# A four-stage language-model tower on one core: zero filling spread over a loop, divisions placed later, and the pattern stage handed over two token tiles at a time

## What was changed

The zeros are now stored in 64 pieces of 992 rows (124 partitions of 4 KB), one issued by GpSimd at the head of each unit of the first attention's loop, in place of 16 stores ahead of it. In the tower, an attention division is issued on DVE ahead of the last choosing round of its step and not behind the first. In the pattern stage the two tiles of a pair are written to two halves of x3: one gelu of 512 columns for a pair, one copy of two aggregates, and one output sum of two tiles; TensorE waits for the hand-over of the pair before, not of the tile before.

```diff
-            for c in range(G):
-                pool.dma_start(scr["xs"][c * SLOTS:(c + 1) * SLOTS, :]..., zeros[:, :]).then_inc(rows_zeroed, 16)
             with pool.Fori(0, NP) as hp:
                 wait_apart(pool, cst, r_ready, hp * NIB)
                 with pool.Fori(0, U) as g:
+                    pool.dma_start(scr["xs"][ds((hp * U + g) * ZR, ZR), :]..., zeros[:, :]).then_inc(rows_zeroed, 16)
...
             def process_acts(f, t):
-                pe.wait_ge(sm["f_practed"], ONE + f * QT + t)
+                pe.wait_ge(sm["f_practed"], ONE + f * 2 + t // 2)
-                    last = mm(x3[:, 0:N_PR], ch_t[:, col(c)], w_pr_t[:, c, :], ...)
+                    last = mm(x3[:, (t % 2) * N_PR:(t % 2 + 1) * N_PR], ch_t[:, col(c)], w_pr_t[:, c, :], ...)
...
             def aggregate(f, a, t):
-                pe.wait_ge(sm["f_aggc"], ONE + f * QT + t)
+                pe.wait_ge(sm["f_aggc"], ONE + f * 2 + t // 2)
-                    last = mm(x3[0:D_PV, 0:P], ...)
+                    last = mm(x3[0:D_PV, col(t % 2)], ...)
...
             def output_acts(f, a, t):
-                pe.wait_ge(sm["f_aggc"], ONE + f * QT + t + 1)
+                pe.wait_ge(sm["f_aggc"], ONE + f * 2 + t // 2 + 1)
...
             def outputs(f, t):
-                pe.wait_ge(sm["f_res"], ONE + f * QT + t)
+                pe.wait_ge(sm["f_res"], ONE + f * 2 + t // 2)
-                    last = mm(x3[:, 0:P], ...)
+                    last = mm(x3[:, col(t % 2)], ...)
...
-                def aggregate(t):
-                    act.wait_ge(sm["f_agg"], ONE + f * QT + t + 1)
-                    nc.scalar.copy(agg_t[:, t % 2, :], x3[0:D_PV, 0:P]).then_inc(sm["f_aggc"], 1)
+                def aggregates(t1):
+                    act.wait_ge(sm["f_agg"], ONE + f * QT + t1 + 1)
+                    act.wait_ge(sm["f_oact"], ONE + f * QT + t1 - 1)
+                    nc.scalar.copy(agg_t[:, :, :].rearrange("p b n -> p (b n)"), x3[0:D_PV, 0:2 * P]).then_inc(sm["f_aggc"], 1)
...
                 for t in S2.get(s, ()):
                     turn_chosen(0, t, N_IN)
-                    act.wait_ge(sm["f_pr"], ONE + f * QT + t + 1)
-                    nc.scalar.activation(pacts[:, t, :], x3[:, 0:N_PR], ACT.Gelu).then_inc(sm["f_practed"], 1)
+                if s in S2:
+                    t0, t1 = S2[s]
+                    act.wait_ge(sm["f_pr"], ONE + f * QT + t1 + 1)
+                    nc.scalar.activation(pacts[:, t0:t1 + 1, :]..., x3[:, :], ACT.Gelu).then_inc(sm["f_practed"], 1)
...
                     turn_chosen(1, t0, N_PR)
-                    aggregate(t0)
                     if s == OUT - 1 and a is not None:
                         heads_silu(a)
                     turn_chosen(1, t1, N_PR)
-                    aggregate(t1)
+                    aggregates(t1)
                     output_act(t0)
                     output_act(t1)
...
-            def finish(f, t):
-                v.wait_ge(sm["f_out"], ONE + f * QT + t + 1)
-                tt(h_out[:, t, :], x3[:, 0:P], tile(f, t), ALU.add).then_inc(sm["f_res"], 1)
+            def finish(f, t0, t1):
+                v.wait_ge(sm["f_out"], ONE + f * QT + t1 + 1)
+                tt(h_out[:, t0:t1 + 1, :], x3[:, 0:2 * P]..., h1[:, ds(f * QT + t0, 2), :], ALU.add).then_inc(sm["f_res"], 1)
...
-                        if SC + 2 <= s < SC + 6:
-                            attn_divide(a, s - SC - 2)
                     if f is not None:
-                        for i, n in todo[1:]:
+                        for i, n in todo[1:-1]:
                             choose(f, i, n)
+                    if a is not None and SC + 2 <= s < SC + 6:
+                        attn_divide(a, s - SC - 2)
+                    if f is not None and len(todo) > 1:
+                        choose(f, *todo[-1])
...
-                        finish(f, S4[s][0])
-                    if f is not None and s in S4:
-                        finish(f, S4[s][1])
+                        finish(f, *S4[s])
```

More of the change, by code:

```diff
@@ L282, in attention0_phase @@
         o_t = sb("o_t", [P, SEQ, P])
-        zeros = sb("zeros", [P, SLOTS])
+        ZR = G * SLOTS // (NP * G)
+        zeros = sb("zeros", [ZR // 8, 8 * P])
         zeros_set = sem("zeros_set")
@@ L532, in _ @@
             pool.wait_ge(zeros_set, ONE + 1)
-            for c in range(G):
-                pool.dma_start(scr["xs"][c * SLOTS:(c + 1) * SLOTS, :].rearrange("(p r) n -> p (r n)", p=P),
-                               zeros[:, :]).then_inc(rows_zeroed, 16)
             with pool.Fori(0, NP) as hp:
@@ L539, in _ @@
                 with pool.Fori(0, U) as g:
+                    pool.dma_start(scr["xs"][ds((hp * U + g) * ZR, ZR), :].rearrange("(p r) n -> p (r n)", r=8),
+                                   zeros[:, :]).then_inc(rows_zeroed, 16)
                     for h in range(2):
@@ L542, in _ @@
                         nc.gpsimd.tensor_copy(p_t[:, h, ds(g * QT, QT), :], p_now[:, h]).then_inc(t_kept, 1)
-            pool.wait_ge(rows_zeroed, 16 * G)
+            pool.wait_ge(rows_zeroed, 16 * NP * G)
         @block.vector
@@ L1206, in store @@
             def store(f):
-                sp.wait_ge(sm["f_res"], ONE + f * QT + QT)
+                sp.wait_ge(sm["f_res"], ONE + f * 2 + 2)
                 sp.dma_start(out[ds(f * QT, QT), :, :].rearrange("t p n -> p t n"),
@@ L1472, in attn_values @@
                 if u == 0 and (not isinstance(a, int) or a >= 1):
-                    pe.wait_ge(sm["f_practed"], ONE + (a - 1) * QT + QT)
+                    pe.wait_ge(sm["f_practed"], ONE + (a - 1) * 2 + 2)
                 if u % 2 == 0:
@@ L1523, in process_acts @@
                 pe.wait_ge(sm["f_ctc"], ONE + f * (3 * QT) + t + 1)
-                pe.wait_ge(sm["f_res"], ONE + f * QT)
-                pe.wait_ge(sm["f_practed"], ONE + f * QT + t)
+                pe.wait_ge(sm["f_res"], ONE + f * 2)
+                pe.wait_ge(sm["f_practed"], ONE + f * 2 + t // 2)
                 for c in range(N_IN // P):
-                    last = mm(x3[:, 0:N_PR], ch_t[:, col(c)], w_pr_t[:, c, :], start=(c == 0), stop=(c == N_IN // P - 1))
+                    last = mm(x3[:, (t % 2) * N_PR:(t % 2 + 1) * N_PR], ch_t[:, col(c)], w_pr_t[:, c, :], start=(c == 0), stop=(c == N_IN // P - 1))
                 last.then_inc(sm["f_pr"], 1)
@@ L1534, in aggregate @@
                 pe.wait_ge(sm["f_ctc"], ONE + f * (3 * QT) + QT + t + 1)
-                pe.wait_ge(sm["f_practed"], ONE + f * QT + QT)
-                pe.wait_ge(sm["f_aggc"], ONE + f * QT + t)
+                pe.wait_ge(sm["f_practed"], ONE + f * 2 + 2)
+                pe.wait_ge(sm["f_aggc"], ONE + f * 2 + t // 2)
                 for c in range(N_PR // P):
-                    last = mm(x3[0:D_PV, 0:P], w_val[:, c, :], ch_t[:, col(c)], start=(c == 0), stop=(c == N_PR // P - 1))
+                    last = mm(x3[0:D_PV, col(t % 2)], w_val[:, c, :], ch_t[:, col(c)], start=(c == 0), stop=(c == N_PR // P - 1))
                 last.then_inc(sm["f_agg"], 1)
@@ L1555, in outputs @@
                 pe.wait_ge(sm["f_ctc"], ONE + f * (3 * QT) + 2 * QT + t + 1)
-                pe.wait_ge(sm["f_aggc"], ONE + f * QT + QT)
-                pe.wait_ge(sm["f_res"], ONE + f * QT + t)
+                pe.wait_ge(sm["f_aggc"], ONE + f * 2 + 2)
+                pe.wait_ge(sm["f_res"], ONE + f * 2 + t // 2)
                 for c in range(N_OUT // P):
-                    last = mm(x3[:, 0:P], ch_t[:, col(c)], w_out[:, c, :], start=(c == 0), stop=(c == N_OUT // P - 1))
+                    last = mm(x3[:, col(t % 2)], ch_t[:, col(c)], w_out[:, c, :], start=(c == 0), stop=(c == N_OUT // P - 1))
                 last.then_inc(sm["f_out"], 1)
@@ L1804, in patterns @@
                     turn_chosen(0, t, N_IN)
-                    act.wait_ge(sm["f_pr"], ONE + f * QT + t + 1)
-                    nc.scalar.activation(pacts[:, t, :], x3[:, 0:N_PR], ACT.Gelu).then_inc(sm["f_practed"], 1)
+                if s in S2:
+                    t0, t1 = S2[s]
+                    act.wait_ge(sm["f_pr"], ONE + f * QT + t1 + 1)
+                    nc.scalar.activation(pacts[:, t0:t1 + 1, :].rearrange("p t n -> p (t n)"), x3[:, :],
+                                         ACT.Gelu).then_inc(sm["f_practed"], 1)
                 for t in SE.get(s, ()):
@@ L1945, in choose @@
                     if r == 0:
-                        wait_apart(v, cst, sm[("f_acted", "f_practed", "f_oacted")[i]], f * QT + t + 1)
+                        if i == 1:
+                            wait_apart(v, cst, sm["f_practed"], f * 2 + t // 2 + 1)
+                        else:
+                            wait_apart(v, cst, sm[("f_acted", None, "f_oacted")[i]], f * QT + t + 1)
                     else:
@@ L1972, in choose @@
                             op1=ALU.mult).then_inc(sm["chosen_done"], 1)
-            def finish(f, t):
-                v.wait_ge(sm["f_out"], ONE + f * QT + t + 1)
-                if t == 0:
```

(6 more changed lines are left out.)

## The computation

```python
h = tok(x)                                  # gather rows of W.T, add b, divide by the norm
h = h + attn0(layernorm(h))                 # 8 heads of 64, softmax, relative keys P_k and relative values P_v
h = h + moe(layernorm(h))                   # top 4 of 16 experts (128-512-128, gelu) and 2 shared experts
h = h + attn1(layernorm(h))                 # silu, q/k layernorm, 8 heads of 16, softmax, silu, output
h = h + patterns(layernorm(h))

def patterns(x):
    a = gelu(x @ input_patterns.T)          # 512 wide, keep the top 64, others 0
    p = gelu(kept(a) @ process_input_weights.T)   # 256 wide, keep the top 128
    v = softmax(top_p) @ process_values[top_idx]  # 64 wide
    o = gelu(v @ output_input_weights.T)    # 512 wide, keep the top 64
    return kept(o) @ output_patterns
```

## The kernel as it stood

| what | before |
|---|---|
| PE busy, whole span | 3217.9 us (77%) |
| DVE busy, whole span | 3114.1 us (74%) |
| ACT busy, whole span | 2110.8 us (50%) |
| DVE busy from 2000 to 3000 us (tower, full passes) | 856.52 us |
| PE busy from 2000 to 3000 us | 837.18 us |
| one full pass of the tower (from one first L1560 of step 15, at 2087.79, to the next, at 2265.34) | 177.55 us |
| ACT copy L1788, mean of one | 523 ns |
| store of zeros, 1984 KB each, x16, issue to landing (median) | 42.0 us |

### Its profile

The page is one execution under the profiler, slowest core; times in us unless marked ns, Lnnn a source line. Parts: engine busy times, 40 slices in busy tenths (PEclk is TensorE's granted clock), DMA queues, the critical chain, the costliest instruction groups (busy, mean ns, idle before and its releaser), DMA issues.

```text
span 4200.6 us, 82283 instructions
## 1 busy us (share of the span) xinstructions
PE 3217.9 (77%) x21496; PEld 2716.7 (65%) x21496; DVE 3114.1 (74%) x9105; ACT 2110.8 (50%) x6246; POOL 987.6 (24%) x1168
## 2 busy tenths in 40 slices
PE   1389999963688888887888878888887877878543
PEld 0268878762577767676776777767677776776422
DVE  5376786637101687988888888888988889897998
ACT  3264474421246556465664656557465564654311
POOL 7311111110221422224222142221323222222000
PEclk9899999976698998989988898888988889897555
DMA  2733233272364534434344343533534344341000
GB/s 87 292 139 125 84 115 124 96 246 70 119 222 145 174 118 129 143 120 156 110 143 130 113 157 102 164 110 123 166 106 155 111 134 134 127 148 38 3 3 3
DMA packets 295812, 523.17 MB, mean 125 GB/s; under 512 B 33051, under 2 KB 170671, under 8 KB 291311
## 3 DMA queue, kind: packets, MB, share of 16 engines
q1 hardware_dynamic: 204463, 410.45, 30.3%
q0 software_dynamic: 21056, 71.35, 4.9%
q10 hardware_dynamic: 69888, 36.72, 2.9%
HBM read 398.84 MB, written 119.54 MB: 123 GB/s over the span
## 4 chain that ended last, share of the span: by engine, by line
PE 33%; issue 14%; ACT 13%; DVE 10%; DMA 2%; POOL 2%; ACTq 1%; DVEq 1%; SPq 0%; POOLq 0%
PE tow_ps_h L1389 7%; PE tow_ps_y L1408 4%; DVE tow_work L1955 4%; DVE tow_best L1949 4%; PE tow_ps_h L1398 4%; ACT tow_p_s L1703 3%; ACT tow_hid L1688 3%; PE tow_ps_x L1459 3%; PE tow_ps_y L1421 2%; PE tow_ps_x L1528 2%; PE tow_ps_x L1479 2%; PE tow_ps_x L1468 2%; PE tow_ps_x L1552 1%; PE tow_ps_x L1560 1%; ACT tow_qk_n L1747 1%
## 5 line engine op out<-in xcount | busy, mean ns | idle before, releaser
L1955 DVE MATCH_REPLACE8 tow_work<-tow_best,tow_work 128x256 f32<-128x256 f32 (+1 forms) x1856 | 983.8, 537 | 0.0
L1949 DVE MAX8 tow_best<-tow_work 128x8 f32<-128x256 f32 (+1 forms) x1856 | 928.7, 542 | 38.4 <-issue 38.4
L1688 ACT ACTIVATE tow_hid<-tow_ps_h,tow_wr 128x128 f32<-128x128 f32 x1984 | 547.8, 377 | 429.6 <-PE tow_ps_h L1389 427.3
L1389 PE MATMUL tow_ps_h<-tow_xs_t,tow_wr 128*128 128x128 f32 x3968 | 620.9, 320 | 108.9 <-DMA tow_wr<-in_wr 48.1
L1389 PEld LDWEIGHTS tow_ps_h<-tow_xs_t,tow_wr 128*128 128x128 f32 x3968 | 580.3, 231 | 140.6 <-issue 96.7
L1408 PE MATMUL tow_ps_y<-tow_wr,tow_hid 128*128 128x128 f32 x3968 | 536.8, 289 | 4.5 <-ACT tow_xs_t L1661 4.5
L1408 PEld LDWEIGHTS tow_ps_y<-tow_wr,tow_hid 128*128 128x128 f32 x3968 | 507.6, 205 | 5.5 <-issue 5.2
L1280 POOL DMA_INDIRECT tow_yg<-scr_xs,tow_pos_g x256 | 251.7, 983 | 216.9 <-DMA scr_xs<-tow_ys 140.2
L1267 POOL DMA_INDIRECT scr_xs<-tow_xr,tow_pos_s x256 | 255.0, 996 | 102.3 <-issue 76.7
L1347 POOL TENSOR_SCALAR tow_pool_tmp<-tow_mv 128x4 f32<-128x4 f32 x16 | 3.6, 222 | 1124.0 <-DVE tow_mv L1926 1124.0
L485 ACT ACTIVATE att_p_s<-att_s_s,att_ntop 128x128 f32<-128x128 f32 x512 | 199.0, 390 | 42.8 <-DVE att_ntop L571 40.0
(11 more groups left out here) (245 smaller groups left out, 6384.2 us busy)
## 6 DMA issues: line engine op xcount, KB each, us to landing
tow_wr<-in_wr SPq DMA_DIRECT2D x496, 514.0 KB, 4.8
att_rel_v<-in_pv SPq DMA_DIRECT2D x128, 256.0 KB, 2.9
scr_xs<-att_zeros POOLq DMA_DIRECT2D x16, 1984.0 KB, 42.0
tow_xs<-scr_xs SPq DMA_DIRECT2D x240, 128.0 KB, 5.1
scr_xs<-tow_ys ACTq DMA_DIRECT2D x240, 128.0 KB, 1.8
att_xg<-scr_xt SPq DMA_DIRECT2D x64, 256.0 KB, 2.7
scr_o<-att_o_t SPq DMA_DIRECT2D x16, 1024.0 KB, 4.9
mix_og<-scr_o SPq DMA_DIRECT2D x16, 1024.0 KB, 7.1
```

The lines of the kernel that those rows point to most:

```text
L1389: last = mm(ps_h[n % 2][:, col(c)], wr[:, s % WB, j, col(c)], xs_t[:, s % 2, col(j)], start=True, stop=True)
L1688: last = nc.scalar.activation(hid[:, s % 2, c, j * P:(j + 1) * P], ps_h[n % 2][:, c * P:(c + 1) * P], ACT.Gelu, bias=wr[:, s % WB, j, 2 * ...
L1949: nc.vector.max(best[:, b, :], src[b]).then_inc(sm["found"], 1)
L1955: nc.vector.match_replace(work[:, b, 0:width], best[:, b, :], src[b], GONE).then_inc(sm["cleared"], 1)
```

## Timing with the edit

New time over old: 0.9738, so faster.

The kernel with the change takes 4079.17 us (median of 4 runs, 4069.23 to 4086.37) against 4191.78 us before (4 runs, 4171.88 to 4194.84). The ratio is 0.9738, with a 95% interval of 0.9706 to 0.9769. The profiled execution took 4077.65 us, with a span of 4075.8 us and a granted clock of 0.870 (before: 0.861).

What follows compares the result with a forecast made beforehand. The prediction saw DMA engines filled by zeros at the opening, and no full engine in the tower, where engines hand work around. Net 4 us over 15 passes (60 us) plus 27 us took 4191 to about 4104; predicted 4105, range 4060 to 4160.

Steps and rivals of the forecast that it cites:

- The output sum: Tower, steps 14 to 18: TensorE's 2.9 us wait, twice a pass, disappears; 5.7 us of a 177.55 us pass.
- the term for the zeros: First attention's opening: loads queue behind 16 stores of zeros; spreading them gives back about 25 to 30 us, 27 counted.
- The later divisions: Tower: remove most of VectorE's 57.2 us standing for values matmuls; alone bring little, but make room for the faster pass.
- The rival: Tower: division three to five rounds late costs 8 us a pass, 120 in all, ending near 4220 us; slower: chance 0.03.
- The joint gelu and copy: Tower: one gelu for two is off the path or worth a few tenths; the copy delays the first output_acts.
- The joint copy's cost: Tower: first output_acts waits for the joint copy behind the second aggregate, under 0.5 us, twice a pass.

## Review

### Why the prediction was right in its direction and on the output sum, and where it was wrong

**Outcome and main cause.** The forecast was 4105 us (4060 to 4160); measured were 4079.17 us, 0.9738 of the time before, 26 us under the forecast. Two parts of the change carry it. One output sum for a pair of tiles, each in its own part of the PSUM bank, alone on the kernel before, gave 0.9864 of its time, 57 us. It took away TensorE's wait for that sum, 124.1 us over the span. The zeros stored in pieces within the loop, alone, gave 0.9886, 48 us: the first head pair's loop ended 50 us earlier. Their product is 0.9752, within the interval of the 0.9738 (0.9706 to 0.9769).

**The output sum: right in the wait, 60 us forecast, 57 measured, partly by luck in the size.** The prediction said that TensorE's wait of 2.9 us, twice a pass, for the sum of a pair's first tile would vanish, and that about 4 us of the 5.7 us a pass would remain. With the output sum alone a pass fell from 178.8 to 174.4 us; with everything but the output sum the kernel took 0.9894 of the time before, no better than with the zeros alone. But what ate the rest was named wrongly. Of the 1.7 us between 5.7 and 4 it charged less than 1 us to TensorE's wait for the joint copy of the aggregates, and named no source for the remainder; the output sum alone, with no joint copy in it, lost its share elsewhere. TensorE arrives earlier at the transposes of the second attention's normalised queries and keys, which aren't ready: its wait there rose from 51.1 to 89.8 us, and behind it ScalarE's wait for GpSimd's scaling from 12.4 to 49.4 us. Behind 3500 us, where 63.9 of the 124.1 us lay, it waits longer for VectorE's chosen activations (50.4 us before, 84.9 us in 8 waits). And the time per pass isn't waiting alone: over 11 full passes the wait for the sum (60.1 us from 1500 to 3400 us) went, 36.0 us came back at the queries and keys, and the passes still gained 48 us. TensorE was idle 33 us less in them and busy 15 us less, at a mean granted clock of 0.89 in place of 0.88. The prediction had no term for the clock; a run that changed only the zeros was busy 11 us less over the same passes, so how much of the 15 us belongs to the output sum stays open.

**The zeros: right cause, size missed, 27 us forecast, 48 to 51 measured.** What failed is the term for the zeros, and it accounts for most of the 26 us between forecast and result. It took the long wait of 27.2 us at the start as the gain, called the other waits overlap, and set the first pair's window of 173 us beside a later one of 158 us. That later window held a relative-values stage and a loop, the first one only the loop: the first pair's stage began at 325.4 us, where its window ended, and 16 units of 7.2 us are 116 us. In fact the start was 27.1 us late, and then the first three units took 17.2, 14.5 and 15.6 us in place of 8.6, 7.2 and 7.2, another 24 us, as each input load met the zeros too: from 150 to 230 us the queue of the zeros held 93.5% of the DMA engines and that of the loads 4.6%. An input load of 256 KB took 10.9 us there (the median over the whole span is 2.7 us), and the relative keys took 32.3 us to land, 6.7 us after the change. Whether the later placing or the smaller pieces of a store (4 KB of a partition in place of 15.5 KB) did it was not separated. The Trainium skill, "DMA: Bandwidth & Descriptors", section "Queues, rings and completion order", says that each DMA engine takes turns between the queue rows that have work, a packet at a time. By that rule a load on a queue of its own doesn't wait for the whole burst, but gets only turns between the packets of the zeros; the trace agrees in that the relative keys, on another queue than the zeros, landed within the burst and took about five times as long. The turns themselves can't be seen in it.

**The later divisions: right that alone they bring little, wrong that they make room for the faster pass.** Alone they gave 1.0027 (1.0 to 1.0053). Added to the output sum they changed nothing (0.9869 against 0.9864), and the whole change with only the divisions put back took 0.9679 (0.9649 to 0.971), no slower than with them. Alone, they cut VectorE's wait for the attention's values matmuls from 57.2 to 3.4 us in 1000, and the waits at the row maxima, the shared sum and the output activations grew by 63 us together. That VectorE was 86% busy was read as a reason why it needed this room; it reached 88% (881.35 of 1000 us) with the output sum alone and the divisions where they were.

**The rival, a late division that holds up TensorE and ScalarE by 8 us a pass, ending near 4220 us: did not come about.** With the divisions alone, TensorE waited for a division at the aggregates 10.6 us in 6 waits over the whole span, and the kernel took 0.3% more at the most likely.

**The joint gelu and copy: not settled.** The prediction had the gelu off the path or worth a few tenths of a us. They were not run alone. The zeros alone times the divisions with the output sum (0.9886 x 0.9869) are 0.9756, and the whole change with 0.9738 leaves them 0.2%; the zeros alone times the output sum alone are 0.9752, and the whole change with the divisions put back, 0.9679, leaves them 0.7%: 8 to 30 us, where each of these ratios is known to 0.3%. With one output sum for each tile again they were worth no more than 0.2% (0.9894 against 0.9886 x 1.0027 = 0.9913). The gelu of 512 columns takes 597 ns, two of 256 took 383 ns each; that saves 0.17 us a pair, or 5 us over 32 pairs even if all of it were on the path. What more there may be would lie in the hand-over, but there the waits only moved: in the whole change ScalarE's wait for the process activations fell from 143.2 to 68.6 us, and its wait for the transposes of the chosen activations rose from 204.4 to 310.9 us. Over the 11 passes the whole change with the divisions put back is 9.4 us shorter than the output sum alone, and 6.4 us of that is TensorE's busy time, which varies from run to run by as much. The joint copy's cost was slightly undersized: TensorE waited for it 17.5 us in 32 waits, 0.55 us each, where under 0.5 us was said. The Trainium skill, "ScalarE: Activation LUTs", section "Rules for kernel authors", budgets about 0.3 us for each ACTIVATE whose bias is a pointer operand, and 0.83 ns for each element. The trace agrees in the slope (214 ns for 256 columns more, 0.84 ns each); the gelus here are given no bias, and their fixed part comes out as 0.17 us.

### What to carry to other kernels

When an engine waits for a buffer to be read, ask where in the reader's program order that read stands: the matmuls here needed only another part of a bank that was free anyway, and one wait of 2.9 us twice a pass, longer at the end, was worth 57 us. Work that nobody needs soon (a fill of 32.5 MB) belongs in pieces between the units of a loop, and its burst is to be priced by when the last delayed unit ends, not by the longest wait. Idle time of an engine that later meets the others again isn't a gain: look for the wait to which it will move, and compare windows only if they hold the same stages.

### What the runs showed of the hardware that was not expected

A burst of stores from GpSimd's queue left the loads of another queue with 4.6% of the DMA engines' time, and a load of 512 KB took 32.3 us in it against 6.7 us with the zeros in pieces. With the same 32.5 MB in 64 pieces of 496 KB the units kept a pace of 7.2 us from the second on, although the DMA share over a later period of 157.4 us rose from 0.32 to 0.51. The same 10,420 matmuls of 11 tower passes took 1632.89 us at a mean granted clock of 0.88 and 1599.32 us at 0.90, and single profiles of kernels with the same passes differ by 11 us in it.
